# First block's head reordered, attention's value products in four runs, second block's head by halves

### Which function is being tuned?

```python
def ffn(x1):                      # D = 1024, H = 2752, R = 16
    w_up = (NF4[up_codes] * repeat(up_absmax, 64)).reshape(H, D).T
    x2 = relu(x1 @ w_up + b_up + x1 @ up_a @ up_b)
    w_down = (NF4[down_codes] * repeat(down_absmax, 64)).reshape(D, H).T
    return x2 @ w_down + b_down + x2 @ down_a @ down_b

def attn(h):                      # 32 heads of 32, 8 key/value heads
    q, k, v = rope(h @ wq.T), rope(h @ wk.T), h @ wv.T
    scores = q @ k.T / sqrt(32)                       # causal
    # of the chunks of 16 keys: the 8 with the highest score of each query
    keep = causal & (top8_chunks(scores) | first_128_keys | last_128_keys)
    return softmax(where(keep, scores, NEG)) @ v @ wo.T

x = x + 0.5 * ffn(layernorm(x))
x = x + attn(layernorm(x))
x = x + 0.5 * ffn(layernorm(x))
```

### Which lines change?

In the first block's head, ScalarE multiplies by the inverse deviation and adds `-mean * rstd` (`shift`) where VectorE subtracted and multiplied. The third pair of banks for the turned input moves from (0, 1) to (4, 5). TensorE makes unit 0 first with the high part of x, then with its low part, and the LoRA inner product behind it; `tail` closes units 0 and 1 after unit 1. ScalarE copies the inner product (`up_inner_hi`) some layers later.

```diff
         def normal(i):                                   # ScalarE
+                act.wait_ge(s_shift, i // 2 + 1)
+                act.activation(x[:, i, :], x[:, i, :], ACT.Identity, scale=rstd[:, i:i + 1], bias=tmp[:, i:i + 1]).then_inc(s_xn, 1)
...
-            normal(0)                                    # VectorE
-            normal(1)
+            shift(0, 2)
             moments(2)
             moments(3)
             spread(2, 4)
             value(0)
             invert(2, 4)
-            normal(2)
+            shift(2, 4)
             x_lo(0)
-            normal(3)
+            w_hi(0)
+            w_lo(0)
             x_lo(1)
-            w_hi(0)
-            lora_a(0)
-            w_lo(0)
-            bend(2)
             x_lo(2)
             x_lo(3)
-            lora_up_b(0)
+            bend(2)
             value(1)
             w_hi(1)
+            lora_a(0)
             bend(3)
             w_lo(1)
-            up_inner_lo()
+            lora_up_b(0)
             for n in range(2, UNITS):
...
+                if n == 2:
+                    up_inner_lo()
                 value(n)
...
             for i in range(2, NCHUNK):                   # ScalarE
-                if i == 2:
-                    up_inner_hi()
...
+                    if i == 2 and k == 1:
+                        up_inner_hi()
...
+            def up_first():                              # TensorE
+                pe.wait_ge(s_xhi, 2 * TM)
+                pe.wait_ge(s_lo, 1)
+                main(0, ((0, 0), (1, 0)))
+                pe.wait_ge(s_xlo, 2 * TM)
+                main(0, ((0, 1),))
+                pe.wait_ge(s_llo, 1)
+                for k in range(DK):
+                    ins = inner(upa, k, XA_BANK, xt, k == 0, k == DK - 1)
+                ins.then_inc(s_inner, 1)
+                pe.wait_ge(s_lo, 2)
+                main(1, ((0, 0), (0, 1), (1, 0)))
+                pe.wait_ge(s_ilo, 1)
+                pe.wait_ge(s_llo, 2)
+                pe.wait_ge(s_rows, 2)
+                tail(0)
+                tail(1)
```

```diff
-    ORDER = [(SCORE, 0), (EXP, 3, 0), (EXP, 3, 1), (TURN, 1), (VALUE, 0, 0), (EXP, 2, 0), (VALUE, 1, 0), (EXP, 2, 1),
-             (VALUE, 2, 0), (EXP, 1, 0), (VALUE, 3, 0), (SCORE, 1), (EXP, 1, 1), (VALUE, 0, 1), (EXP, 0, 0), (VALUE, 1, 1),
-             (TURN, 0), (EXP, 0, 1), (VALUE, 2, 1), (VALUE, 3, 1)]
+    ORDER = [(SCORE, 0), (EXP, 3), (VALUE, 0, 0), (VALUE, 1, 0), (EXP, 2), (VALUE, 2, 0), (VALUE, 3, 0), (TURN, 1),
+             (SCORE, 1), (EXP, 1), (VALUE, 0, 1), (VALUE, 1, 1), (EXP, 0), (VALUE, 2, 1), (VALUE, 3, 1), (TURN, 0)]
...
         for G in range(N):                               # VectorE
-            for t in range(OT):
-                if G + AHEAD[t] < N:
-                    rows(G + AHEAD[t], t)
-            if G >= 1:
-                invert(G - 1)
+            if G + AHEAD[0] < N:
+                rows(G + AHEAD[0], 0)
+            if G >= 2:
+                invert(G - 2)
+            if G + AHEAD[1] < N:
+                rows(G + AHEAD[1], 1)
+        invert(N - 2)
         invert(N - 1)
```

```diff
     def normal(dve, i):
-        dve.tensor_scalar(xn[:, i, :], res[:, i, :], mv[:, i, 0:1], rstd[:, i:i + 1], ALU.subtract, ALU.mult).then_inc(s_xn, 1)
+        for half in range(2):
+            cols = slice(half * 512, (half + 1) * 512)
+            dve.tensor_scalar(xn[:, i, cols], res[:, i, cols], mv[:, i, 0:1], rstd[:, i:i + 1], ALU.subtract, ALU.mult).then_inc(s_xn, 1)
...
+        def up_first():
+            pe.wait_ge(s_lo, 1)
+            for half in range(2):
+                ks = range(half * DK // 2, (half + 1) * DK // 2)
+                pe.wait_ge(s_xhi, 2 * (TM - 1) + half + 1)
+                main(0, ks, ((0, 0), (1, 0)))
+                pe.wait_ge(s_xlo, 2 * (TM - 1) + half + 1)
+                main(0, ks, ((0, 1),))
...
+        f2.turn(pe, 0)
         pe.wait_ge(s_y, HALVES * OT)
-        keep_busy(9)
-        f2.turn(pe, 0)
-        keep_busy(6)
+        keep_busy(11)
         f2.turn(pe, 1)
         f2.tensor(pe)
```

More of the change, by code:

```diff
@@ L186, in projection @@
     s_qt, s_qhi, s_qlo = m_.sem("q_transposed"), m_.sem("q_hi"), m_.sem("q_lo")
-    s_high, s_low, s_low_scalar, s_twice = m_.sem("high_placed"), m_.sem("low_placed"), m_.sem("low_placed_scalar"), m_.sem("high_twice")
+    s_high, s_low, s_low_scalar = m_.sem("high_placed"), m_.sem("low_placed"), m_.sem("low_placed_scalar")
+    s_twice = [m_.sem(f"high_twice{i}") for i in range(3)]
+    TWICE = [0] * (NT + 1) + [1, 2, 2]
     def lows(engine, n):
@@ L246, in copy_high @@
         sp.wait_ge(s_high, QUAD * (i + 1))
-        sp.dma_start(stack(i, second_row(i)).bitcast(F32), stack(i, 0).bitcast(F32)).then_inc(s_twice, 16)
+        sp.dma_start(stack(i, second_row(i)).bitcast(F32), stack(i, 0).bitcast(F32)).then_inc(s_twice[TWICE[i]], 16)
     def load_rest(sp, first):
@@ L276, in first_placed @@
         eng.wait_ge(s_v, NT)
-        eng.wait_ge(s_twice, 16 * FIRST_GROUPS)
+        for stage in range(2):
+            eng.wait_ge(s_twice[stage], 16 * TWICE.count(stage))
         eng.wait_ge(s_low, lows("vector", FIRST_GROUPS))
@@ L281, in all_placed @@
     def all_placed(eng):
-        eng.wait_ge(s_twice, 16 * len(ITEMS))
+        eng.wait_ge(s_twice[2], 16 * TWICE.count(2))
         eng.wait_ge(s_low, lows("vector", len(ITEMS)))
@@ L575, in ffn_first @@
         s_seq, s_ones, s_var, s_sd = m.sem("vector_seq"), m.sem("ones"), m.sem("var"), m.sem("sd")
-        s_xn, s_pt, s_xhi, s_xlo = m.sem("xn"), m.sem("x_transposed"), m.sem("x_hi"), m.sem("x_lo")
+        s_shift, s_xn, s_pt, s_xhi, s_xlo = m.sem("shift"), m.sem("xn"), m.sem("x_transposed"), m.sem("x_hi"), m.sem("x_lo")
         s_keep, s_rows, s_lhi, s_llo = m.sem("keep"), m.sem("bias_rows"), m.sem("lora_hi"), m.sem("lora_lo")
@@ L596, in turn_bank @@
         def turn_bank(i, half):
-            return ((2, 3), (6, 7), (0, 1))[i % 3][half]
+            return ((2, 3), (6, 7), (4, 5))[i % 3][half]
         def used(n):
@@ L776, in deviation, with normal @@
                 act.activation(rstd[:, a:b], var[:, a:b], ACT.Sqrt).then_inc(s_sd, 1)
+            def normal(i):
+                act.wait_ge(s_shift, i // 2 + 1)
+                act.activation(x[:, i, :], x[:, i, :], ACT.Identity, scale=rstd[:, i:i + 1], bias=tmp[:, i:i + 1]).then_inc(s_xn, 1)
             act.wait_ge(s_ones, 1)
@@ L784, in _ @@
             chain(1, 0)
+            normal(0)
+            normal(1)
             chain(1, 1)
@@ L788, in _ @@
             x_hi(1)
+            normal(2)
+            normal(3)
             chain(1, 2)
-            chain(1, 3)
             x_hi(2)
-            chain(1, 4)
             x_hi(3)
-            chain(1, 5)
+            for k in range(3, NL):
+                chain(1, k)
             for k in range(NL // 2):
@@ L832, in invert, with shift @@
                 inverse_root(dve, seq.link, rstd[:, a:b], var[:, a:b], tmp[:, a:b])
-            def normal(i):
-                dve.tensor_scalar(x[:, i, :], x[:, i, :], mv[:, i, 0:1], rstd[:, i:i + 1], ALU.subtract, ALU.mult).then_inc(s_xn, 1)
+            def shift(a, b):
+                dve.scalar_tensor_tensor(out=tmp[:, a:b], in0=mv[:, a:b, 0], scalar=-1.0, in1=rstd[:, a:b],
+                                         op0=ALU.mult, op1=ALU.mult).then_inc(s_shift, 1)
             def lora_a(i):
@@ L1033, in inner, with main, tail @@
                 return pe.matmul(ps[0:RANK, bank, 0:tokens], a[:, k, 0, :], moving[:, 1, k, :], start=False, stop=last)
+            def main(j, pairs):
+                w = [part(j, hl).rearrange("p (k h) -> p k h", k=DK) for hl in range(2)]
+                for k in range(DK):
+                    for wi, xi in pairs:
+                        pe.matmul(ps[:, UP_BANKS[j % UB], 0:tokens], w[wi][:, k, :], xt[:, xi, k, :],
+                                  start=(k == 0 and wi == 0 and xi == 0), stop=False)
+            def tail(j):
+                pe.matmul(ps[:, UP_BANKS[j % UB], 0:tokens], upb[:, j * P:(j + 1) * P], xa[:], start=False, stop=True).then_inc(s_use, 1)
+            def up_first():
[5 more added lines that the diff above has]
+                pe.wait_ge(s_llo, 1)
+                for k in range(DK):
+                    ins = inner(upa, k, XA_BANK, xt, k == 0, k == DK - 1)
[7 more added lines that the diff above has]
+                tail(1)
             def up(j):
@@ L1038, in up @@
                 after(pe, s_hlo, j - UB + 1)
[L1039 to L1048, removed]
+                main(j, ((0, 0), (0, 1), (1, 0)))
                 if j == EARLY:
                     pe.wait_ge(s_llo, 3)
-                pe.matmul(out, upb[:, j * P:(j + 1) * P], xa[:], start=False, stop=True).then_inc(s_use, 1)
+                tail(j)
             def hidden_inner(j):
@@ L1101, in _ @@
                 turn(i)
[L1102 to L1107, removed]
+            up_first()
+            for j in range(2, HT):
                 up(j)
@@ L1308, in outputs @@
```

(63 more changed lines are left out.)

### What does the profiler show before the change?

The page is one execution under the profiler, slowest core; times in us unless marked ns, Lnnn a source line. Parts: engine busy times, 40 slices in busy tenths (PEclk is TensorE's granted clock), DMA queues, the critical chain, the costliest instruction groups (busy, mean ns, idle before and its releaser), DMA issues.

```text
span 625.0 us, 8517 instructions; the slowest of 8 cores (621.9 to 625.0 us)
## 1 busy us (share of the span) xinstructions
PE 578.4 (93%) x3251; PEld 451.0 (72%) x3251; DVE 490.9 (79%) x845; ACT 419.4 (67%) x425; POOL 73.7 (12%) x86
## 2 busy tenths in 40 slices
PE   0497999999999999999999869999999899999997
PEld 0465778787878888887788644555477899997886
DVE  5989999999995899978868797898468555555442
ACT  6669999999994999993556576666731444444340
POOL 1000000000000000000132235475630000000000
PEclk9998999999999999999999868999999999999999
DMA  8952444544549666385654142121172554455541
GB/s 247 324 214 102 177 167 180 203 169 179 194 170 252 218 210 220 135 224 172 197 138 121 34 94 109 35 70 35 35 220 51 173 166 160 164 167 176 194 134 68
DMA packets 31993, 98.42 MB, mean 157 GB/s; under 512 B 4288, under 2 KB 6464, under 8 KB 31472
## 3 DMA queue, kind: packets, MB, share of 16 engines
q1 hardware_dynamic: 30768, 97.32, 47.8%
q0 software_dynamic: 1184, 0.56, 0.6%
HBM read 70.07 MB, written 26.21 MB: 154 GB/s over the span
## 4 chain that ended last, share of the span: by engine, by line
PE 65%; ACT 16%; DVE 13%; issue 3%; DMA 2%; SPq 0%; POOL 0%; DVEq 0%; ACTq 0%
PE f_ps L1043 17%; ACT f_wf L757 14%; PE f_ps L1397 10%; PE f_ps L1424 10%; PE f_ps L498 5%; PE at_po L1813 4%; PE at_pst L1793 3%; PE at_psc L1827 3%; PE f_ps L1067 3%; PE at_psc L1762 2%; DMA f_wf<-codes 1%; PE f_ps L1031 1%; PE f_ps L1033 1%; DVE at_cm L1678 1%; PE at_pa L1781 1%
## 5 line engine op out<-in xcount | busy, mean ns | idle before, releaser
L757 ACT ACTIVATE f_wf<-f_wf 128x2048 f32<-128x2048 f32 (+1 forms) x144 | 244.3, 1763 | 10.5 <-DVE f_wf L880 9.5
L1043 PE MATMUL f_ps<-f_xt,f_hilo 128*128 128x512 f32 x528 | 126.4, 396 | 4.2 <-DVE f_hilo L912 4.2
L1067 PE MATMUL f_ps<-f_hilo,f_ht 128*128 128x512 f32 x528 | 121.6, 390 | 0.1
L1043 PEld LDWEIGHTS f_ps<-f_xt,f_hilo 128*128 128x128 f32 x528 | 100.9, 191 | 28.4 <-DVE f_hilo L912 4.6
L1067 PEld LDWEIGHTS f_ps<-f_hilo,f_ht 128*128 128x128 f32 x528 | 98.8, 188 | 21.9 <-DVE f_hilo L912 0.9
L1249 DVE TENSOR_TENSOR f_hilo<-f_wf,f_hilo 128x1024 fp32r<-128x1024 f32 x44 | 53.9, 1225 | 41.1 <-ACT f_hilo L1346 41.1
L1346 ACT ACTIVATE f_hilo<-f_wf 128x1024 fp32r<-128x1024 f32 x44 | 46.4, 1056 | 34.7 <-PE f_ps L1424 31.5
L1397 PE MATMUL f_ps<-f_xt,f_hilo 128*128 128x256 f32 x528 | 66.6, 282 | 0.0
L1397 PEld LDWEIGHTS f_ps<-f_xt,f_hilo 128*128 128x128 f32 x528 | 64.7, 188 | 0.2
L1424 PE MATMUL f_ps<-f_hilo,f_ht 128*128 128x512 f32 x264 | 62.2, 395 | 0.0
L1424 PEld LDWEIGHTS f_ps<-f_hilo,f_ht 128*128 128x128 f32 x264 | 49.2, 188 | 11.8
(11 more groups left out here) (177 smaller groups left out, 749.1 us busy)
## 6 DMA issues: line engine op xcount, KB each, us to landing
f_wf<-codes SPq DMA_DIRECT2D x44, 512.0 KB, 4.2
weights<-f_wf SPq DMA_DIRECT2D x44, 512.0 KB, 2.8
f_wf<-weights SPq DMA_DIRECT2D x44, 512.0 KB, 3.3
qkv_wnat<-w_qkv SPq DMA_DIRECT2D x12, 512.0 KB, 4.3
at_wnat<-w_o SPq DMA_DIRECT2D x8, 512.0 KB, 4.3
f_under_h<-x SPq DMA_DIRECT2D x4, 512.0 KB, 8.8
f_under_x<-x SPq DMA_DIRECT2D x1, 2048.0 KB, 11.2
x<-f_under_x SPq DMA_DIRECT2D x8, 256.0 KB, 4.6
```

The source lines that it names most:

```text
L757: act.activation(chunk(i), chunk(i), ACT.Prelu, scale=scale, bias=bias, alpha=alpha).then_inc(s_chain, 1)
L1043: pe.matmul(out, w[wi][:, k, :], xt[:, xi, k, :], start=(k == 0 and wi == 0 and xi == 0), stop=False)
L1067: ins = pe.matmul(ps[:, OUT_BANKS[h][t], :], ht[:, hi, j, t * P:(t + 1) * P], w[wi][:, jj, :], start=(j == 0 and hi == 0 and wi == 0), sto ...
```

### How fast was the old version?

| what | before |
|---|---|
| timed executions, us | 648.87, 644.23, 626.17 |
| profiled execution, us | 626.77 |
| span of its slowest core, us | 625.0 |
| TensorE matmul busy (PE) | 578.4 us, 93% |
| TensorE weight load busy (PEld) | 451.0 us, 72% |
| VectorE busy (DVE) | 490.9 us, 79% |
| ScalarE busy (ACT) | 419.4 us, 67% |
| GpSimd busy (POOL) | 73.7 us, 12% |
| granted TensorE clock, means of the cores | 0.972 to 0.989 |

### What was predicted before the run?

The prediction took TensorE to bound most of the span, through its late starts and waits. First head 4.5, attention 4.5 and second head 2 made 11 us off the profiled 626.77 us: 616 us, range 609 to 624.

### Did it help?

Run time went up by 1.3%.

The changed kernel took 634.37 to 636.42 us in four executions, a median of 635.23 us. The kernel before, with one more execution beside them (628.41 us), had a median of 636.32 us (626.17 to 648.87). By the medians the two are the same; the ratio of the executions that are compared is 1.0134, with a 95% interval of 1.0093 to 1.0176. That comparison leaves out executions in which one half of the chip ran at a lower TensorE clock than the other, but two of the changed kernel's four had a pair of cores at the lower clock in each half and stayed in, while the two of the kernel before that it counts (626.17 and 628.41 us) had none, by their times.

The account below looks back on a forecast made before the run.

Parts of the forecast that it names:

- The first block's head ends when VectorE and ScalarE deliver the weights of unit 3: First block's head: Prelu layers fill ScalarE's idle 5.77 us and two norms leave VectorE, which gives 4.5 us.
- TensorE's early start on unit 0: First block's head: starting unit 0 earlier is worth nothing beyond the 4.5 us, as TensorE then waits longer for unit 3.
- TensorE's clock, put at nothing: Whole kernel: the sum had no term for the clock; its 11 us came off the profiled 626.77 us.
- Attention: Attention: three runs of value products fewer in each of 8 groups give 8.4 us, taken as 4.5 us because of VectorE.
- The term of TensorE: Attention: 8 value products hold TensorE 0.57 us, 16 hold it 0.79; each change of kind costs about 0.35, 8.4 in all.
- VectorE, the bound that was named: Attention: VectorE is busy 8.97 of 10 us, so at most a tenth of some 65 us can go before it binds.
- its strongest way to a slower kernel: Attention: values' copy waits for last turn's placing, TensorE waits 2.5 us in each of 8 groups; 640 us, over 2% slower: 0.06.
- The second block's head: Second block's head: turns no longer behind filler, halves, and unit 0 started on high parts give about 2 us.
- The semaphore split in three: The semaphore split was expected to give nothing.

### Why was the prediction wrong?

The forecast was 616 us, in a range of 609 to 624; measured were 635.23 us. The main cause is the granted TensorE clock. In each of the four executions one or two pairs of cores had a lower mean clock (0.93 against 0.98) and spans some 20 us longer, and the metric is the slowest core. In the profiled execution four cores kept the clock and had spans of 610.8 to 614.2 us, and four had 0.81 for about 160 us (two from 31 us, two from 63 us, by their clock rows) and spans of 630.6 to 632.9 us. In later runs on two chips both kernels had executions without the low clock. There the changed kernel took 616.3 us (a single execution) against 625.5 to 629.1, and 617.9 against 626.9 (ratio 0.9855, interval 0.9836 to 0.9875), close to the forecast.

Point by point:

- **The first block's head ends when VectorE and ScalarE deliver the weights of unit 3, and it gives 4.5 us: right.** Unit 3 started at 53.98 us where it had started at 58.93 on the same core, and ScalarE's idle time of 5.77 us ahead of its copy of the LoRA inner product was gone. With only this head changed the kernel took 621.2 us against 627.5, and the medians of its cores' spans fell from 623.1 to 617.9. TensorE's early start on unit 0 was indeed worth next to nothing: with the inner product put back ahead of it, unit 3 started at 55.30 in place of 55.43 us and the kernel took 616.7 us. How much of the gain is the later copy and how much the norms that left VectorE was not separated.
- **TensorE's clock, put at nothing: this is the step that failed.** The forecast subtracted its 11 us from one execution of 626.77 us, though two of the three timed executions of the same kernel had taken 644 and 649 us. It also took as free that TensorE starts unit 0 early and "then waits longer for unit 3". That wait grew from 4.2 to 5.8 us, behind full-size matmuls that started at 26 us and not at 38. With that order the kernel had a pair of cores at the low clock in 7 of 8 executions on one chip and took a median of 636.0 us; with the inner product first, and nothing else changed, in none of 6 on the same chip, and took 616.7 us. So on that chip this order makes the low clock far more frequent. It isn't the order alone: the kernel before also makes the inner product first, and had the low clock in 5 of 11 executions there.
- **Which side of the order does it stays open.** In profiles on two chips eight cores fell to 0.81 at 62 to 64 us, 2 to 6 us after the clock had come back from the gap ahead of unit 3. But one pair fell at 31 us, ahead of the gap. On a chip where every execution had the low clock, the first fall came at 32.6 to 35.1 us on all eight cores, also ahead of the gap, and with the inner product first at 42.3 to 44.3 us: it moved with the start of the full-size matmuls, from 25 to 27 us to 36 to 38 us. On the chip with 7 of 8 the kernel with the inner product first had a restart too, at half the clock for 3.4 us from 63 to 66 us on five of its eight cores, and none of them fell to 0.81. Twenty-two filler matmuls that closed the gap gave no low clock in 4 executions, but the changed kernel beside it had it in only one of 4.
- **The low clock isn't the change's alone.** Besides the 5 of 11 just named, the kernel before had it in none of 29 and none of 7 executions on two chips, and in all 11 on one where the changed kernel had it in all 8 too (636.6 against 648.0 us). That the change makes it likelier than the kernel before does is suggested (4 of 4 against 2 of 4 by their times, 7 of 8 against 5 of 11, 1 of 4 against 0 of 7) and not settled.
- **What it costs.** At 0.81 a unit's 24 matmuls took 6.47 us, at the full clock 5.62. That is 0.85 us for each of the 22 or so units that fit into 160 us, an estimate of 19 us, and the spans agree (631 to 633 against 611 to 614).
- **Attention: right in direction, 4.5 us forecast, 2.3 to 2.6 measured.** The forecast had put the saving of three runs fewer at 1.05 us a group on TensorE, cut to 4.5 us in all by VectorE. The term of TensorE was mis-sized: a full-width run of 16 value products holds it for 1.00 us and a narrower one for 0.79, where the forecast took 0.79 for all; and of the seven runs before, one was narrow and held it for 0.36 us only. That is 5 x 0.57 + 0.36 + 0.79 = 4.00 us a group before and 2 x 1.00 + 2 x 0.79 = 3.58 after, 0.4 us less. A whole group took 10.23 us where it had taken 10.70, waits included. VectorE, the bound that was named, is nearly full in the middle of attention, 9.72 of 10 us where it was 8.97, and TensorE, which was busy for all of each 10 us, is busy for 9.4 to 9.7. A wait grew as well, the one that the forecast named as its strongest way to a slower kernel: the copy of the values now stands behind the placing of the last turn. It costs 3.1 us in three waits, where it had been 0.2, and not the 20 us of that rival; that the rival's 640 us lies near the measured 635 is chance. Waits of TensorE, window of attention, and busy times by window, core 0 of the changed kernel:

```profile
PE at_po L1866 <- ACT at_raw L1684: 3.1, 3, 2.0
```

```profile
410.00:420.00 10.00, 9.68 (x104) 5.50 (x103) 9.72 (x31) 6.85 (x13) 6.32 (x6) 1.00 0.16 54
```

```profile
406.00 1.07 PE L1866 MATMUL at_po<-at_prob,qkv_va 128*32 128x256 f32 x16 [0.54 <-ACT at_raw L1684]
407.00 0.73 PE L1843 MATMUL at_pst<-qkv_qa,qkv_ka 128*128 128x512 f32 x2
...
407.90 0.86 PE L1866 MATMUL at_po<-at_prob,qkv_va 128*32 128x256 f32 x16
408.69 0.66 PE L1831 MATMUL at_pa<-qkv_ident,at_added 128*128 128x128 f32 x4
```

- **The second block's head: right, 2 us forecast, 2.8 measured** (from the last output product to the last up matmul 77.5 us in place of 80.3).
- **The semaphore split in three: no time was expected of it, and it was not measured by itself.**

The terms at the full clock, 4.0 + 2.6 + 2.8 = 9.4 us, are the 9.3 us between the medians of the cores' spans (623.1 and 613.8). The forecast had 11.

### What carries over to other kernels?

With eight cores and the slowest as the metric, look at each core's clock before a single ratio: a kernel whose cores were some 10 us shorter at the full clock got a ratio of 1.013, as the two sides of the ratio had different clocks. Where the timed executions of one kernel already lie 20 us apart, a forecast made from the fastest needs a term for the others. An earlier start that only moves idle time in front of the next wait buys next to nothing, and isn't free: it changes when TensorE works and rests, and on one chip kernels that differed in that alone took 636.0 and 616.7 us. When runs of small matmuls are joined, price the joined run by its own width, and look for the engine that has under a tenth of its time free.

### What did the runs show of the hardware?

The clock had a third level, 0.81, beside 0.50 and 1.00. It came to pairs of cores (0 and 1, 2 and 3, 4 and 5, 6 and 7); in the first profile the other pair of the same die kept the full clock. There and on the chip with 7 of 8 it lasted 160 to 162 us, with a stretch at 0.50 inside on two cores, and ended while TensorE was busy without a pause (40 matmuls in 10 us at 180 us, 45 at 230 us). On the chip where every execution had it, it came in many stretches of 4 to 53 us on four cores and of 15.2 us on the others. How often it came differed from chip to chip: the kernel before had it in 0 of 29, 11 of 11, 5 of 11 and 0 of 7 executions. The Trainium skill (TensorE: Matmul & The Clock Gate, Part 1: The HAM clock gate) has a peak-current limiter that grants 13/16 of the clock, 81.2%, once three cores of a die run dense matmuls. The level agrees with the 0.81 of these traces. By that section it takes the whole die and holds while the load lasts. Where every execution had it, the four cores of a die did first fall within 2 us of each other; in the first profile it took one pair of each die and let go after about 160 us under load. With all eight cores busy, every execution would have it by that section, but 42 of the 58 executions of the kernel before on the four chips just counted had none, so the measurement decides.
